# Four graph layers, 256 nodes: first attention layer with destinations on partitions, one-head layers with fp32 products

### What is the reference?

```python
def gat_layer(x, W, a_src, a_dst, bias, src, dst, heads, out_c, concat):
    h = (x @ W).reshape(n, heads, out_c)
    al_s = jnp.einsum('nhc,hc->nh', h, a_src)
    al_d = jnp.einsum('nhc,hc->nh', h, a_dst)
    e = jax.nn.leaky_relu(al_s[src] + al_d[dst], 0.2)
    m = jax.ops.segment_max(e, dst, num_segments=n)
    ex = jnp.exp(e - m[dst])
    z = jax.ops.segment_sum(ex, dst, num_segments=n)
    alpha = ex / (z[dst] + 1e-16)
    out = jax.ops.segment_sum(h[src] * alpha[:, :, None], dst, num_segments=n)
    ...
# the second layer; the third is the same with 4 heads of 512
h = jax.nn.elu(gat_layer(h, W1, ..., heads=8, out_c=96, concat=True))
x = x + gat_layer(h, W2, ..., heads=1, out_c=768, concat=False)
```

### Which lines change?

In the first attention sublayer of the second layer, and in both one-head sublayers, the scores now have destinations on partitions. The source terms come as broadcast rows from fp32 matmuls of `al` with the identity; maxima, leaky relu and the exponential follow on the same side, so the destination terms are a column scalar and the exponential's bias. TensorE transposes the exponentials (fp32), one VectorE instruction multiplies them by the counts on the way out of PSUM, and the output product is one fp32 matmul, not three fp32r ones, with a column of ones that gives the sum. The output has destinations on partitions as well, so the inverse sum is a column scalar; the elu is done there, and TensorE transposes its result. The hidden width of 768 is now held in 6 tiles of 128 and not 8 of 96, so the second weight matrix takes 3 blocks and not 4. The attention scores of the one-head sublayers are taken with one multiply-and-sum instruction per 256 columns, with no low half of the tile; the rows `arow2` and the bias are loaded at the start of the layer. GpSimd has no work in these parts apart from the weight blocks. The 4-head sublayer stays as it was.

```diff
-W_LN, ..., W_AL1, W_B1, W_PT, W_U = 18, ..., 13, 8, 16, 4
+W_LN, ..., W_AL1, W_PT, W_U = 18, ..., 10, 20, 4
 # TensorE
+            def score_rows(h, bank, half):
+                for t in range(NT):
+                    m = pe.matmul(ps[:, bank, half * N + t * P:half * N + (t + 1) * P],
+                                  al[:, 0, t, h:h + 1].broadcast_to([P, P]), identity, start=True, stop=True)
+                return m
+            def exp_transposes(n, slot, bank):
+                pe.wait_ge(S("ex_ready"), n + 1)
+                for st in range(NT):
+                    for dt in range(NT):
+                        m = pe.transpose(ps[:, bank, st * N + dt * P:st * N + (dt + 1) * P],
+                                         e[:, slot, dt, st * P:(st + 1) * P], identity)
+                m.then_inc(S("pT_mm"), 1)
+            def attention_N(order):
...
+                def trans(h):
+                    if h >= 2:
+                        pe.wait_ge(S("pT_ready"), h - 1)
+                    exp_transposes(h, h % ES, 4 + h % 2)
+                def outputs(h):
+                    pe.wait_ge(S("pT_ready"), h + 1)
...
+                            m = pe.matmul(dst, pT[:, h % 2, st, dt * P:(dt + 1) * P],
+                                          hN[:, st, h * HW:(h + 1) * HW], start=st == 0, stop=st == NT - 1)
+                    m.then_inc(S("outn_mm"), 1)
             def attention_1(a):
                 keep_warm(W_AL1, 7)
                 pe.wait_ge(S("al_ready"), a + 1)
...
-                keep_warm(W_PT, 5)
-                pe.wait_ge(S("pt_lo"), nh[0] + 1)
+                score_rows(0, 0, 0).then_inc(S("rows_mm"), 1)
+                keep_warm(W_PT, 7)
+                exp_transposes(n, 0, 7)
...
-                            m = mm3(pe, ps[:, 2 * dt + fc, 0:w], q,
-                                    (hH[:, st, fc * 384:fc * 384 + w], hL[:, st, fc * 384:fc * 384 + w]),
-                                    st == 0, st == NT - 1)
+                            m = pe.matmul(ps[:, 2 * dt + fc, 0:w], pT[:, 0, st, dt * P:(dt + 1) * P],
+                                          hN[:, st, fc * 384:fc * 384 + w], start=st == 0, stop=st == NT - 1)
-            attention_T(0, H1, 4, H1, C1, 1, (0, 0, 0, 0),
-                        "d2 f0 d3 f0 f0 s0 o0 f1 d4 s1 o1 f2 d5 s2 o2 f3 d6 s3 o3 d7 s4 o4 s5 o5 s6 o6 s7 o7 "
-                        "f4 f4 f4 z0 z1 f4 z2 f4 f4 z3 f4 f4")
-            natural_units(G1B, H1, C1, 0, H1 // 2)
+            attention_N("r0 r1 r2 r3 t0 t1 o0 t2 o1 t3 o2 t4 o3 t5 o4 t6 o5 g0 t7 o6 o7")
+            units_1()
 # ScalarE
+            def exps_N(n, slot, h, c2_count):
+                act.wait_ge(S("lr_ready"), n + 1)
+                act.wait_ge(S("c2_ready"), c2_count)
+                for dt in range(NT):
+                    m = act.activation(e[:, slot, dt, :], e[:, slot, dt, :], ACT.Exp, bias=c2[:, dt, h:h + 1])
+                m.then_inc(S("ex_ready"), 1)
+            attention_N("r0 r1 r2 r3 x0 x1 x2 x3 x4 x5 y0 x6 x7 h0 h1 y1 h2 h3")
 # GpSimd
-            attention_T(0, C1, 0, G1B, "p0 p1 p2 p3 p4 p5 p6 p7 g0 g1 g2 g3")
 # VectorE
+            def tiles_units(a, i0, layer, k, bycol, cols_done):
...
+                            m = dve.tensor_tensor_reduce(tmp[:, 2 * v + t, :], ps[:, ubank(layer, cb), t * 256:(t + 1) * 256],
+                                                         arow2[:, v, cs], 1.0, 0.0, ALU.mult, ALU.add,
+                                                         alp[:, v, t, cb:cb + 1])
+            def maxima_N(h, n, row, msk):
...
+                    m = dve.tensor_tensor_reduce(tmp[:, mxs[0] % 2 * 2 + dt, :], row, mask[:, msk, dt, :], 1.0, -3.0e38,
+                                                 ALU.add, ALU.max, mx[:, dt, h:h + 1])
+            def lrelu_N(h, slot, n, row, small):
+                for dt in range(NT):
+                    m = dve.scalar_tensor_tensor(e[:, slot, dt, :], row, ald08[:, dt, h:h + 1], small, ALU.add, ALU.max)
+                m.then_inc(S("lr_ready"), 1)
+                def evict(h):
+                    dve.wait_ge(S("pT_mm"), h + 1)
...
+                    dve.scalar_tensor_tensor(pT[:, h % 2, :, :].rearrange("p s n -> p (s n)"), ps[:, 4 + h % 2, :], 1.0,
+                                             cnt[:, :, :].rearrange("p s n -> p (s n)"),
+                                             ALU.min, ALU.mult).then_inc(S("pT_ready"), 1)
+                def normalise(i):
...
+                    for dt in range(NT):
+                        for h in range(h0, h1):
+                            m = dve.scalar_tensor_tensor(uN[:, dt, h * C1:(h + 1) * C1], out_of(h, dt)[:, 0:C1],
+                                                         rzN[:, dt, h:h + 1], b1row[:, h * C1:(h + 1) * C1], ALU.mult, ALU.add)
-            attention_T(0, H1, 4, H1, C1, 1, 0, cnt[:], (0, 0, 0, 0),
-                        "x0 x1 x2 x3 B0 x4 x5 T0 x6 m0 m1 x7 B1 w0 w1 m2 T1 m3 w2 m4 w3 m5 w4 m6 w5 m7 w6 w7 "
-                        "i0 n0 n1 g0 n2 g1 n3 g2 g3")
+            attention_N("M0 M1 C0 L0 L1 M2 M3 M4 M5 M6 M7 C1 V0 L2 V1 L3 V2 L4 V3 L5 V4 N0 L6 V5 E0 L7 V6 V7 "
+                        "K0 N1 K1 N2 E1 K2 K3")
```

More of the change, by code:

```diff
@@ L70 @@
 FR = 3
-ngroups = (0, 2, 3, 5)
 PS_ = 3
@@ L246, in hn_bank, with ubank, row_bank, outn_bank @@
             return 6 if t == 0 else 0
-        def ubank(cb):
-            return 4 + cb
+        def ubank(layer, cb):
+            return (2 if layer == 1 else 4) + cb
+        def row_bank(p):
+            return (3, 0, 1, 2)[p]
+        def outn_bank(h, dt):
+            return (6 if h < 4 else 0) + dt
+        def out_of(h, dt):
+            c0 = dt * HW if h == H1 - 1 else h % 4 * HW
+            return ps[:, 5 if h == H1 - 1 else outn_bank(h, dt), c0:c0 + HW]
         def src_natural(bank):
@@ L371, in natural, with unit @@
                 m.then_inc(S("w_used"), 1)
-            def natural_units(i0, k, kp, steps0, pairs):
+            def unit(i0, n, layer, k, bycol):
+                kt, cb = unit_order(k, bycol)[n]
+                if n % UPB == 0:
+                    w_wait(i0 + n // UPB)
+                wb = wblock(i0 + n // UPB, UPB, 256)
+                for t in range(NT):
+                    m = mm3(pe, ps[:, ubank(layer, cb), t * 256:(t + 1) * 256],
+                            tuple(h[:, kt, t * P:(t + 1) * P] for h in (gTH, gTL)),
+                            tuple(q[:, n % UPB, :] for q in wb), kt == 0 and t == 0, kt == k - 1, skip_group_check=True)
+                if n % UPB == UPB - 1:
+                    m.then_inc(S("w_used"), 1)
+                elif kt == k - 1:
+                    m.then_inc(S("col_done"), 1)
@@ L375, in natural_units, with units_1, units_2 @@
+            def units_1():
+                pe.wait_ge(S("pT_ready"), H1)
+                for n, (kt, cb) in enumerate(unit_order(KT, BY1)):
+                    if n == 7:
+                        elu_transposes(1)
+                    if n in (0, 6, 9, 11):
+                        pe.wait_ge(S("gT_lo"), (0, 6, 9, 11).index(n) + 1)
+                    unit(G1B, n, 1, KT, BY1)
+            def units_2():
                 keep_warm(W_U, 4)
+                pe.wait_ge(S("rz_ready"), H2 // 2)
                 seen = 0
-                pe.wait_ge(S("rz_ready"), pairs)
@@ L378, in natural_units @@
[L378 to L381, removed]
+                for n, (kt, cb) in enumerate(unit_order(CT2, BY2)):
                     if kt // 2 >= seen:
-                        pe.wait_ge(S("gt_ready"), steps0 + kt // 2 + 1)
+                        pe.wait_ge(S("gt_ready"), kt // 2 + 1)
                         seen = kt // 2 + 1
[L385 to L393, removed]
+                    unit(G2B, n, 3, CT2, BY2)
@@ new lines, in elu_transposes @@
+            def elu_transposes(q):
+                for t in range(NT):
+                    pe.wait_ge(S("eluN_ready"), 2 * q + t + 1)
+                    for j in range(3):
+                        kt = 3 * q + j
+                        bank = outn_bank(4 * q, 0) + j // 2
+                        m = pe.transpose(ps[:, bank, j % 2 * N + t * P:j % 2 * N + (t + 1) * P],
+                                         uN[:, t, kt * P:(kt + 1) * P], identity)
+                        if t == 1 and j:
+                            m.then_inc(S("gT_mm"), 1)
@@ L691, in attention_1 @@
             def attention_1(a):
+                n = H1 + a // 2
                 keep_warm(W_AL1, 7)
                 pe.wait_ge(S("al_ready"), a + 1)
[L695 to L700, removed]
@@ L906, in tiles_natural, with store_tile, tiles_heads, tiles_units @@
                     split_hi(i0 + j + 3)
[L908 to L916, removed]
+            def store_tile(n, bank, j):
+                act.wait_ge(S("al_mul"), n + 1)
+                act.copy(hN[:, :, j * 256:(j + 1) * 256], src_natural(bank)).then_inc(S("gh_hi"), 1)
+            def tiles_heads(i0):
+                for j in range(3):
```

(80 more changed lines are left out.)

225 lines of the change are left out of this document (163 added, 62 removed).

### What does the profiler show before the change?

One profiled execution on the slowest core, in us unless ns is written; L12 is line 12 of the kernel. 1 busy time (PEld: TensorE's weight loads), 2 busy tenths in 40 slices (PEclk: granted clock), 3 DMA queues, 4 the chain that ended last, 5 costly groups with the idle time before them and its releaser, 6 DMA issues.

```text
span 818.8 us, 14039 instructions
## 1 busy us (share of the span) xinstructions
PE 748.9 (91%) x5211; PEld 657.9 (80%) x5211; DVE 555.6 (68%) x825; ACT 455.6 (56%) x602; POOL 495.6 (61%) x281
## 2 busy tenths in 40 slices
PE   7999998899999899998899999989889899897987
PEld 4579998777777799998677777878779789697976
DVE  7961348399999633146699999446766767787573
ACT  4943442589989635433798989444355234463221
POOL 0003883599999858854799999785146238338700
PEclk9999999999999899998899999999999999999899
DMA  8022452421313035533331220553102335203200
GB/s 324 6 110 78 154 193 78 129 66 40 78 38 116 19 117 174 193 116 111 82 78 40 60 56 1 194 186 141 40 1 85 134 139 191 78 1 118 76 20 39
DMA packets 19637, 79.86 MB, mean 98 GB/s; under 512 B 3584, under 2 KB 4480, under 8 KB 19328
## 3 DMA queue, kind: packets, MB, share of 16 engines
q1 hardware_dynamic: 18448, 73.49, 28.0%
q10 hardware_dynamic: 1136, 5.64, 1.9%
HBM read 65.74 MB, written 0.79 MB: 81 GB/s over the span
## 4 chain that ended last, share of the span: by engine, by line
PE 55%; DVE 25%; POOL 7%; issue 6%; ACT 4%; DMA 1%; SPq 0%; DVEq 0%; POOLq 0%; ACTq 0%
PE ps L258 11%; PE ps L260 10%; PE ps L259 10%; PE ps L501 7%; PE ps L517 6%; DVE prod L1298 5%; POOL fold L1059 5%; PE ps L403 3%; DVE ru L1487 2%; PE ps L354 2%; DVE h2H L1152 1%; PE ps L526 1%; PE ps L404 1%; PE ps L480 1%; DVE tmp L1365 1%
## 5 line engine op out<-in xcount | busy, mean ns | idle before, releaser
L1043 POOL TENSOR_TENSOR wL<-wraw,wH 128x1536 fp32r<-128x1536 f32 x68 | 239.3, 3522 | 194.3 <-ACT wH L766 194.1
L1059 POOL TENSOR_TENSOR fold<-prod 128x512 f32<-128x512 f32 x176 | 219.6, 1281 | 21.9 <-PE ps L517 14.6
L1298 DVE TENSOR_TENSOR prod<-ps,qT 128x1024 f32<-128x1024 f32 x192 | 223.7, 1218 | 13.3 <-PE ps L517 8.1
L868 ACT ACTIVATE ps<-ps,bcol 128x1024 f32<-128x1024 f32 x192 | 204.9, 1089 | 21.6 <-PE ps L501 21.2
L501 PE MATMUL ps<-sel,lhs 128*128 128x512 f32 x384 | 140.6, 450 | 17.4 <-DVE prod L1298 13.5
L766 ACT CAST wH<-wraw 128x1536 fp32r<-128x1536 f32 x71 | 104.8, 1478 | 43.2 <-PE ps L260 43.2
L258 PE MATMUL ps<-wH,hTH 128*128 128x256 f32 x384 | 108.8, 283 | 4.1 <-DVE hTL L1148 3.2
L517 PE MATMUL ps<-eye,fold 128*128 128x128 f32 x704 | 108.6, 278 | 2.5 <-POOL fold L1059 2.2
L259 PE MATMUL ps<-wL,hTH 128*128 128x256 f32 x384 | 108.4, 282 | 0.0
L260 PE MATMUL ps<-wH,hTL 128*128 128x256 f32 x384 | 108.4, 282 | 0.0
L517 PEld LDWEIGHTS ps<-eye,fold 128*128 128x128 f32 x704 | 88.7, 147 | 21.0 <-issue 2.3
(11 more groups left out here) (216 smaller groups left out, 1588.1 us busy)
## 6 DMA issues: line engine op xcount, KB each, us to landing
wraw<-in_weights SPq DMA_DIRECT2D x71, 768.0 KB, 4.2
lhs<-qgH SPq DMA_DIRECT2D x32, 96.0 KB, 2.8
lhs<-qgL SPq DMA_DIRECT2D x32, 96.0 KB, 2.4
lhs<-hgH SPq DMA_DIRECT2D x14, 192.0 KB, 2.7
lhs<-hgL SPq DMA_DIRECT2D x14, 192.0 KB, 3.1
arow<-in_att ACTq DMA_DIRECT2D x3, 768.0 KB, 4.2
arow<-in_att ACTq DMA_DIRECT2D x1, 2048.0 KB, 7.2
qT<-in_qT SPq DMA_DIRECT2D x1, 1536.0 KB, 8.4
```

The source lines that it names most:

```text
L868: act.activation(z, z, ACT.Sigmoid, bias=bcol[:, 12 + ft:13 + ft]).then_inc(S("sig_ready"), 1)
L1043: pool.tensor_tensor(wL[:, i % SPL, :], wraw[:, i % RAW, :], f(wH[:, i % SPL, :]), ALU.subtract)\
L1059: pool.tensor_tensor(fold[:, k % FR, :], src[:, 0:CH // 2], src[:, CH // 2:CH], ALU.add)\
L1298: dve.tensor_tensor(prod[:, k % PR, :].rearrange("p (l n) -> p l n", n=NB), banks(2 * (k % ZR), 2).rearrange("p (l n) -> p l n", n=NB), q. ...
```

### How long did it take before?

| what | value |
|---|---|
| median of three | 818.71 us |
| the profiled execution | 820.58 us, its span 818.8 us |
| TensorE busy | 748.9 us (91%), mean granted clock 0.978 |
| VectorE busy | 555.6 us (68%) |
| GpSimd busy | 495.6 us (61%) |
| ScalarE busy | 455.6 us (56%) |
| chain that ended last | PE 55%, DVE 25%, POOL 7%, issue 6%, ACT 4% |
| first attention layer, end of its weight product to the scores of its one-head sublayer | 571.7 to 639.2 us of the span |
| its one-head sublayer, scores to the start of the output product | 639.2 to 647.8 us |
| the other one-head sublayer, the same part | 776.7 to 784.8 us |

### Did it help?

The kernel now needs 2.7% less time.

The changed kernel takes 797.09 us (median of four, 796.75 to 797.61) where the kernel before takes 819.25 us (median of four): 0.9728 of it, 95% interval 0.971 to 0.9746, 22 us less. The forecast was 789 us, with a range of 781 to 798.

The account below looks back on a forecast made before the run. The prediction took the softmax's round trips, not TensorE's throughput, to bound the first attention layer's end. Gains of 25 us there, 2 per one-head sublayer less under 1, and 2 in the 4-head layer made 30: 789 us, range 781 to 798.

Parts of the forecast that it names:

- The end is set by the softmax's round trips, not by TensorE's throughput.: First attention layer: 67.5 us from the eight heads' scores to the one-head sublayer's scores are a chain of softmax steps.
- Then through a 4.19 us load that starts only at 625.84 us.: First attention layer: the late load of attention rows is on the chain, ahead of three VectorE tiles; the change removes it.
- A head costs TensorE about 2.3 us (four transposes, four products).: 8-head attention: TensorE's time per head, priced from four fp32 matmuls of 128 columns in 1.17 us, some 0.3 each.
- the 18.5 forecast: 8-head attention: eight heads at 2.3 us each on TensorE take 18.5 us.
- 42 us in place of 67.5, a gain of 25.: First layer, eight heads' scores to one-head scores: 9, 18.5, 7, 5, 1.5 and 1 us make 42.
- the way to the last maximum: First layer, start of the 8-head softmax: 9 us up to the last maximum.
- the way from the last counted weights to gT: First layer, behind the eight heads: the late elu with its transposes and splits takes 7 us.
- the units behind it: Second weight product of the first layer: the seven units left after the late elu take 5 us.
- Each one-head sublayer ... 2 us each: One-head sublayers, scores to output product: 6.5 us for about 8.6, without second row, row copy and halves; 2 us each.
- fp32 output products give back under 1 us in all: Output products made in fp32: they cost under 1 us in all, against the one-head sublayers' gain.
- The 4-head layer's last tiles: 2 us: End of the 4-head layer: its last tiles lose their low halves and a reduction, 2 us gained.
- The feared way to a slower kernel: Attention and units: without fillers TensorE's clock halves, some 40 us of matmuls double, about 829 us; chance of slower 0.03.

### Why was the prediction right in direction and range, and where its sum was off?

**The main cause.** The whole gain is in the 8-head attention sublayer: from its scores to those of the one-head sublayer, 67.5 us became 45.3, 22.2 us less. That the median moved by as much (819.25 to 797.09 us) is partly luck, as gains and losses elsewhere cancel. Most of it, 16.4 us, is the softmax's chain of steps ahead of the second weight product, 46.3 us before and 29.9 after. The weight product itself gave 3.4 (17.3 and 13.9 us), and the scores taken behind it 2.3 (3.9 and 1.5 us). Inside the chain it is the sum of several steps, none of which carries it alone; the largest lies behind the heads, where the inverse sums went into rows. The marks inside the two traces are the first and last multiplication by the counts and the last part of gT:

| part of the sublayer | before | after | after, first heads finished late |
|---|---|---|---|
| scores to first counted weights | 12.5 | 10.9 | 10.9 |
| first to last counted weights | 19.5 | 18.0 | 12.4 |
| last counted weights to gT ready | 22.4 | 8.5 | 16.5 |
| gT ready to the next scores | 13.2 | 7.9 | 7.9 |

What runs support: with the inverse sums and their broadcast rows left out of the kernel before, this sublayer was 5.9 us shorter (the kernel 0.9912 of before), all of it behind the heads; with GpSimd's low half of the exponentials left out, 2.9 us (0.9953); with both out and also the keep-warm matmuls between the first heads, 10.8 us (0.9875). In the changed kernel, finishing the first four heads behind the last and not between the heads cost 2.4 us, and the one-head scores in two steps, multiply and sum, cost 2.0 us. That is some 15 of the 22 us, if the parts taken from the two kernels may be added. Of the rest, 3.4 us are the weight product of 18 units in place of 24: it ran without a gap for 17.3 us in all six kernels with 24 units. The remainder is read from the traces alone and was not isolated.

**"The end is set by the softmax's round trips, not by TensorE's throughput."** Right for the way to the second weight product, which gave 16.4 of the 22.2 us; the product behind it, 17.3 us of matmuls without a gap, was TensorE's throughput. TensorE was busy for 22.73 of 25.8 us in the first part of the sublayer before, and a part of that was keep-warm matmuls that nothing needs; taking out GpSimd's pass with TensorE's work unchanged gave time. The keep-warm matmuls were on the chain of waits, 0.93 us between heads, and yet cost nothing among the heads: without them the eight heads took 19.4 us and not 19.5. The sublayer was then 68.0 us, 0.5 more, with a stretch at half clock behind the heads.

**"Then through a 4.19 us load that starts only at 625.84 us."** Wrong as a reason. With that load put at the start of the layer in the kernel before, the sublayer was only 0.3 us shorter, since the third tile of scores was not ready much earlier.

**"A head costs TensorE about 2.3 us (four transposes, four products)."** The price was wrong. At the full clock the changed kernel's head takes 0.63 us for the transposes and 0.88 for the products, 1.5 in all: four transposes are four instructions of TensorE, where four fp32 products are eight, and the price came from such products. The eight heads did take 18.0 us, near the 18.5 forecast, but by luck: the mean clock was 0.54 over 7 us among them, and the finishing of the first four heads is in it. With keep-warm matmuls in TensorE's idle stretches the clock stayed at 1.00, the sublayer took 43.2 us, and the kernel 0.9695 of before in place of 0.9728.

**"42 us in place of 67.5, a gain of 25."** It was 45.3. The mis-sized terms: the way to the last maximum, 10.1 us for 9, in which one small instruction of VectorE took 1.9 us; the way from the last counted weights to gT, 8.5 for 7; and the units behind it, 6.4 for 5. The halved clock is 2.1 us of the difference.

**"Each one-head sublayer ... 2 us each; fp32 output products give back under 1 us in all."** Mis-sized: from scores to the first inverse sum 0.8 us were gained in the first and 0.5 in the second, 1.3 for the 3 forecast. Against the steps that went, the first part of the output product takes 2.84 us for 2.50, and one small instruction of VectorE that makes the terms takes 1.58 us in the first and one takes 3.45 in the second, beside GpSimd's weight split, where its like takes 0.16. **"The 4-head layer's last tiles: 2 us"** was met: 19.4 became 17.3.

**The step that failed is one the sum didn't have.** The forecast put nothing on the layer's start, and it took 28.9 us for 24.9. ScalarE issues four DMAs ahead of the layer norm's square root where it issued two, and they take some 2.1 us in all; the normalisation begins 3.1 us behind the last addition and not 1.6, and the weight product starts 7.5 us behind it and not 5.3. These 2.2 us come with the change: with two of the four issues moved behind the square root the product again started at 5.3. Between the product and the scores 0.5 us were gained. The other 2.4 us are the product itself, 15.5 us for 13.1, whose first part ran at a granted clock of 0.50, and they are not shown to come from the change. It took 15.5 us as well in the kernel before with the inverse sums left out, whose code is the same up to there, and 13.1 in two other forms of the changed kernel that issue the same four DMAs. With the two issues moved the clock stayed at 1.00 and the stretch took 24.4 us, 3.9 less than in the same kernel without the move, of which 1.6 are the earlier start. The whole kernel, 0.9679 for 0.9695, doesn't resolve it.

The feared way to a slower kernel, TensorE at half clock, did happen, but for some 14 us between 577 and 600, 10 at the layer's start and in the last product (4.62 us for 3.09), not for the whole 40. In the sublayer it cost 2.1 us. The last product is no price of the change: it took 4.62 us as well in the kernel before without inverse sums, and 3.08 in the changed kernel with the first heads finished late. Fewer waits gave more than that took.

The sizes of the terms, 30 us forecast: 25 became 22.2, 3 became 1.3, 2 stayed 2.1, and 4.1 and 1.4 went the other way unforeseen, which leaves 20 us of span; the profile also began the layer 4.1 us earlier, which lies within what this moment varies by (541.5 to 546.6 us, same code). The medians say 22, which leaves the time near the upper end of the range.

### What carries over to other kernels?

Where a softmax is followed by a product, put the destinations on the partitions if the rest of the chain allows it: the inverse sum is then a column, and needs no reciprocal over a row, no broadcast and no copies, nor a wait for the sums of all heads, which together were the largest single part here (5.9 us). A place in the chain of waits is not a price: a 4.19 us load and 0.93 us matmuls stood in it and gave 0.3 us and nothing when taken away. When a change takes work off TensorE, look at its granted clock in the stretches behind every new idle time, and at what else the same change adds to a short stretch such as a layer's start. Look at the same stretch in several kernels with the same code before a fall of the clock is put down to the change: two such falls here, 2.4 and 1.5 us, came and went without it.

### What did the runs show of the hardware that was not expected?

The granted clock fell from 1.00 to the lower of its two levels (0.50, 1.2 GHz) in stretches in which TensorE was nearly idle: 0.62 us busy in 4.8 us ahead of the layer's first product, 1.31 in 6 among the heads. Among the heads it fell in all three changed kernels without keep-warm matmuls there, and stayed at 1.00 in both with them. Ahead of the layer's first product the idle share did not decide alone: with the code of before, TensorE busy for 4.84 of 8.6 us, it stayed at 1.00, and with the same code and 5.03 of 8.5 us it fell. The Trainium skill, "TensorE: Matmul & The Clock Gate", "What's actually happening", describes a clock set by how busy the array has been, with two levels only; the rows agree with the two levels, and among the heads with the rule. The last output product, of the same 16 instructions, ran at 1.00 in the kernel before and in the changed kernel with keep-warm matmuls in its attention, 150 us earlier, and at 0.63 in the changed kernel. It ran at 0.63 in the kernel before without inverse sums too, and at 1.00 in the changed kernel with the first heads finished late; what decides there was not found.

Small instructions of VectorE waited for GpSimd. In the changed kernel one that scales 16 numbers per partition took 2.17 us, and VectorE's timeline and GpSimd's show it ending with a weight split that had begun before it:

```profile
571.74 2.17 DVE L1551 TENSOR_SCALAR ald<-al 128x16 f32<-128x16 f32 x1
573.82 0.16 DVE L1552 TENSOR_SCALAR ald<-al 128x16 f32<-128x16 f32 x1
```

```profile
570.43 3.44 POOL L1184 TENSOR_TENSOR wL<-wraw,wH 128x1536 fp32r<-128x1536 f32 x1 [0.78 <-ACT wH L860]
```

It ends at 573.9, as the split does; its like behind it takes 0.16 us. In the second one-head sublayer the same instruction, on 2 numbers per partition, took 3.45 us, from 751.22 to 754.67, and a split that began at 751.16 ended at 754.66. The Trainium skill, "SBUF — State Buffer", "Who interferes with whom", says that VectorE and GpSimd share a pair of ports as an exclusive lock, which an instruction of VectorE needs where it has two inputs in SBUF or runs in a 2-port mode. The runs agree on the two inputs: the multiplication by the counts, both inputs in SBUF, took 1160 ns beside GpSimd's low halves and 682 without them. Its successor, with one input in PSUM, takes 687, but GpSimd is idle beside it. The small instruction has one input in SBUF, and in which mode it ran no row shows.

DMA issues held ScalarE, which makes them, for 0.44 to 0.70 us each where rows are broadcast over the partitions. In the chain of waits of after:

```profile
545.89 0.44 ACTq L1124
546.36 0.49 ACTq L1129
546.88 0.70 ACTq L1139
547.60 0.49 ACTq L1132
```
